# Reordering VectorE and GpSimd in a layer pipeline, with one power over ten columns for two LayerNorms

## The diff under test

The buffers of the mean and variance and of the deviations of r2 and h become halves of one buffer each (mv_2h, rstd_2h). GpSimd fills both halves with one power over ten columns, under one semaphore, where it made two of five; in the first three steps, where r2 is not yet there, and in the last, where h is no more, it covers five. The power stands right behind the addition of be2. One scatter moves from ahead of it to behind it, the power for r1 moves ahead of a scatter, and the last scatter moves behind the power for h2. VectorE takes the moments of h right behind the attention's division and ahead of the router's top 2, and makes the shift of r1 right behind the moments of r1, ahead of the addition into h2 and the moments of h2. The instructions are otherwise those of before.

```diff
         head_mask = sb("head_mask", 128, 128 + H)
-        neg_half = sb("neg_half", 128, NT)
+        neg_half = sb("neg_half", 128, 2 * NT)
         rows = sb("rows", 128, 128)
...
         hkeep = sb("hkeep", 128, B * TP)
-        stats_h, mv_h, rstd_h = sb("stats_h", 128, NT, 9), sb("mv_h", 128, NT, 2), sb("rstd_h", 128, NT)
+        mv_2h, rstd_2h = sb("mv_2h", 128, 2 * NT, 2), sb("rstd_2h", 128, 2 * NT)
+        stats_h, mv_h, rstd_h = sb("stats_h", 128, NT, 9), mv_2h[:, NT:, :], rstd_2h[:, NT:]
         src = sb("src", 128, 2, TP)
...
-        stats_2, mv_2, rstd_2, shift_2 = sb("stats_2", 128, NT, 9), sb("mv_2", 128, NT, 2), sb("rstd_2", 128, NT), sb("shift_2", 128, NT)
+        stats_2, mv_2, rstd_2, shift_2 = sb("stats_2", 128, NT, 9), mv_2h[:, 0:NT, :], rstd_2h[:, 0:NT], sb("shift_2", 128, NT)
         n2 = sb("n2", 128, TP)
...
                 need(pool, used, b)
-                nc.gpsimd.tensor_tensor(rstd[:], mv[:, :, 1], neg_half[:], ALU.pow).then_inc(s[x + "_rstd"], 1)
+                nc.gpsimd.tensor_tensor(rstd[:], mv[:, :, 1], neg_half[:, 0:NT], ALU.pow).then_inc(s[x + "_rstd"], 1)
+
+            def inv_std_2h(i):
+
+                new, old = live(i), live(i - 3)
+                if old:
+                    need(pool, s["r2_moments"], i - 2)
+                    need(pool, s["n2_ready"], i - 3)
+                if new:
+                    need(pool, s["h_moments"], i + 1)
+                    need(pool, s["src_ready"], i)
+                lo, hi = 0 if old else NT, 2 * NT if new else NT
+                if lo < hi:
+                    done = nc.gpsimd.tensor_tensor(rstd_2h[:, lo:hi], mv_2h[:, lo:hi, 1], neg_half[:, lo:hi], ALU.pow)
+                    done.then_inc(s["r2h_rstd"], 1)
...
-                cuts = (3, 3, 7) if isinstance(i, int) and i == B + 2 else (7, 8, 9)
+                cuts = 4 if isinstance(i, int) and i == B + 2 else 8
                 if isinstance(i, int) and i == 1:
...
                     need(pool, s["dest_set"], b + 1)
-                    send(b, 1 - par, 0, cuts[0])
+                    send(b, 1 - par, 0, cuts - 1)
                 b = i - 1
...
                     nc.gpsimd.tensor_tensor(hb, hb, bc(be2_bc), ALU.add).then_inc(s["hb_ready"], 1)
+                inv_std_2h(i)
                 b = i - 5
                 if live(b):
-                    send(b, 1 - par, cuts[0], cuts[1])
-                b = i - 3
-                if live(b):
-
-                    inv_std(b, mv_2, rstd_2, "r2", s["n2_ready"])
-                b = i - 5
-                if live(b):
-
-                    send(b, 1 - par, cuts[1], cuts[2])
-                b = i
-                if live(b):
-
-                    inv_std(b, mv_h, rstd_h, "h", s["src_ready"])
+                    send(b, 1 - par, cuts - 1, cuts)
                 b = i - 3
                 if live(b):
                     need(pool, s["n2_ready"], b + 1)
                     nc.gpsimd.tensor_tensor(t3(n2[:]), t3(n2[:]), bc(g2_bc), ALU.mult).then_inc(s["n2g_ready"], 1)
+                b = i - 1
+                if live(b):
+
+                    inv_std(b, mv_1, rstd_1, "r1", s["n1_ready"])
                 b = i - 5
                 if live(b):
-                    send(b, 1 - par, cuts[2], 10)
-                b = i - 1
-                if live(b):
-
-                    inv_std(b, mv_1, rstd_1, "r1", s["n1_ready"])
+                    send(b, 1 - par, cuts, 9)
                 b = i - 3
                 if live(b):
                     inv_std(b, mv_3, rstd_3, "h2", s["n3_ready"])
+                b = i - 5
+                if live(b):
+
+                    send(b, 1 - par, 9, 10)
...
-                need(dve, s[x + "_rstd"], b + 1)
+                need(dve, s["r2h_rstd"] if x == "r2" else s["r1_rstd"], b + 4 if x == "r2" else b + 1)
                 need(dve, used, b)
...
                     last.then_inc(s["attn_ready"], 1)
+                b = i
+                if live(b):
+
+                    dve.wait_ge(s["consts_ready"], CONSTS)
+                    need(dve, s["h_kept"], b + 1)
+                    moments(b, kept(b), stats_h, mv_h, s["stats_h_done"], s["h_moments"])
                 b = i - 4
...
-                    dve.wait_ge(s["consts_ready"], CONSTS)
-                    need(dve, s["h_kept"], b + 1)
-                    moments(b, kept(b), stats_h, mv_h, s["stats_h_done"], s["h_moments"])
-                b = i
-                if live(b):
-
                     need(dve, s["src_transposed"], b - 1)
-                    normalise(b, [tile(src[:, par, :], t) for t in range(NT)], pair(psA, 0, 1), mv_h, rstd_h, s["h_rstd"], s["src_ready"])
+                    normalise(b, [tile(src[:, par, :], t) for t in range(NT)], pair(psA, 0, 1), mv_h, rstd_h, s["r2h_rstd"], s["src_ready"])
                 b = i - 1
                 if live(b):
                     need(dve, s["proj_done"], b + 1)
                     moments(b, pair(psB, 0, 1, 256), stats_1, mv_1, s["stats_1_done"], s["r1_moments"])
+                b = i - 1
+                if live(b):
+
+                    shift(b, mv_1, rstd_1, shift_1, "r1", s["n1_ready"])
                 b = i - 3
...
                     moments(b, kept(b), stats_3, mv_3, s["stats_3_done"], s["h2_moments"])
-                b = i - 1
-                if live(b):
-
-                    shift(b, mv_1, rstd_1, shift_1, "r1", s["n1_ready"])
                 b = i - 4
```

More of the change, by code:

```diff
@@ L164, in build @@
         NAMES = """first_loaded eps_ready lift_mean lift_step lift_ready fold_done fold_step folded weights_loaded consts_ready setup_pool setup_pe setup_act setup_dve x_loaded_even x_loaded_odd x_transposed xs_ready u_ready h_ready
-            h_transposed h_kept stats_h_done h_moments h_rstd src_ready src_transposed srcT_ready
+            h_transposed h_kept stats_h_done h_moments r2h_rstd src_ready src_transposed srcT_ready
             kv_done k_exp k_act v_ready km_ready q_done q_exp q_act qm_ready kvacc_done kv_masked num_done den_ready z_ready attn_ready
             attn_transposed attnT_ready proj_done stats_1_done r1_moments r1_bias r1_rstd n1_ready n1_transposed
-            x1T_ready ffn1_done hid_ready ffn2_done r2_ready stats_2_done r2_moments r2_bias r2_rstd
+            x1T_ready ffn1_done hid_ready ffn2_done r2_ready stats_2_done r2_moments r2_bias
             n2_ready n2g_ready hb_ready h2_ready stats_3_done h2_moments h2_rstd n3_ready n3_copied n3_transposed xnT_ready
```

## What the kernel has to compute

```python
h = _L0_tok_ref(x, W, b)                 # 16 x 623 x 128, filter with tau from the last position
h = h + _L0_attn_ref(_layernorm(h), ...) # linear attention, LN (r1), FFN 128-512-128, LN (r2)
h = h + _L0_ffn_ref(_layernorm(h), ...)  # top 2 of 8 experts, silu(h1) * h2, fc2, weighted sum

def _layernorm(x, axis=-1, eps=1e-05):
    m = jnp.mean(x, axis=axis, keepdims=True)
    v = jnp.var(x, axis=axis, keepdims=True)
    return (x - m) / jnp.sqrt(v + eps)
```

## The kernel as it stood

| part of the span, us | PE busy | DVE busy | ACT busy | POOL busy | granted clock |
|---|---|---|---|---|---|
| 0 to 60, first loads and steps | 29.44 | 25.74 | 14.74 | 12.68 | 0.90 |
| 60 to 450, the steps | 327.90 | 282.55 | 248.60 | 265.96 | 0.99 |
| 450 to 505, the last steps | 29.63 | 26.34 | 19.41 | 41.31 | 0.69 |
| 505 to 770, the experts | 242.98 | 196.94 | 136.53 | 195.09 | 0.94 |
| 770 to 826, the sums and stores | 0.95 | 27.36 | 1.39 | 5.40 | 0.54 |

### One profiled run, no edit

How to read it: one execution, slowest core, us unless ns; L and a number is a source line. 1 busy time by engine, 2 the same in 40 slices (tenths; PEclk the granted TensorE clock), 3 DMA queues, 4 the chain that set the end, 5 groups by cost and what they waited for, 6 DMA issues and landing times.

```text
span 825.1 us, 17516 instructions
## 1 busy us (share of the span) xinstructions
PE 630.9 (76%) x4777; PEld 576.2 (70%) x4777; DVE 558.9 (68%) x2148; ACT 420.7 (51%) x1014; POOL 520.4 (63%) x572
## 2 busy tenths in 40 slices
PE   2668788888778887888877734399999999999300
PEld 1557587777767777777766533299999999999300
DVE  3355778777787677776766356277777777777365
ACT  1225566667566676567655521155555555555200
POOL 2111035787778877788776777267878777777500
PEclk9979899999999999999999955599999999999755
DMA  4600001111110111110000112323333333332399
GB/s 108 178 19 2 18 20 30 32 41 48 44 38 27 46 47 39 57 37 29 25 22 20 33 32 72 83 76 90 95 94 92 90 90 90 90 95 81 106 366 319
DMA packets 76151, 60.22 MB, mean 73 GB/s; under 512 B 11554, under 2 KB 69684, under 8 KB 76116
## 3 DMA queue, kind: packets, MB, share of 16 engines
q1 hardware_dynamic: 52980, 33.51, 14.9%
q0 software_dynamic: 12416, 21.20, 7.6%
q10 hardware_dynamic: 10720, 5.11, 2.1%
HBM read 32.43 MB, written 27.28 MB: 72 GB/s over the span
## 4 chain that ended last, share of the span: by engine, by line
POOL 37%; issue 19%; DVE 18%; PE 15%; DMA 6%; ACT 3%; SPq 1%; DVEq 1%; POOLq 1%; ACTq 0%
POOL yrows L473 14%; POOL xrows L402 13%; DVE stats L730 4%; DMA fc1T<-yrows 3%; PE psA L1259 3%; PE psB L1259 3%; DVE src L747 3%; PE psC L1270 3%; POOL rstd L390 3%; POOL hkeep L430 2%; POOL rstd_h L390 2%; POOL turns L471 2%; DVE mv L735 2%; DVE stats_h L730 2%; DVE hkeep L875 1%
## 5 line engine op out<-in xcount | busy, mean ns | idle before, releaser
L402 POOL DMA_INDIRECT xrows<-n3x,slot_i x160 | 189.0, 1181 | 49.0 <-issue 47.2
L473 POOL DMA_INDIRECT yrows<-n3x,hidT x164 | 162.6, 991 | 37.8 <-issue 25.8
L660 ACT ACTIVATE n3x<-attn,hidT 128x128 f32<-128x128 f32 x164 | 57.0, 394 | 90.9 <-DVE attn L973 90.9
L990 DVE COPY fc_now<-fc1T 128x512 f32 x164 | 65.4, 440 | 51.5 <-issue 51.4
L390 POOL TENSOR_TENSOR rstd<-mv,neg_half 128x5 f32<-128x5 f32 x48 | 63.4, 1322 | 45.6 <-DVE mv L735 45.2
L1054 PE MATMUL psC<-x1T,w 128*128 128x320 f32 x256 | 88.5, 451 | 0.6 <-ACT x1T L543 0.3
L1259 PE MATMUL psA<-km,fc_now 128*128 128x128 f32 x656 | 88.0, 278 | 0.0
L1259 PE MATMUL psB<-km,fc_now 128*128 128x128 f32 x656 | 87.5, 277 | 0.0
L1270 PE MATMUL psC<-tail,srcT 128*128 128x128 f32 x656 | 86.7, 275 | 0.0
L504 ACT ACTIVATE hidT<-psC,cols 128x320 f32<-128x320 f32 x128 | 64.9, 550 | 40.6 <-PE psC L1054 40.5
L1061 PE MATMUL psC<-w,hidT 128*128 128x128 f32 x640 | 81.9, 275 | 0.0
(11 more groups left out here) (216 smaller groups left out, 1373.6 us busy)
## 6 DMA issues: line engine op xcount, KB each, us to landing
hidT<-xrows SPq DMA_DIRECT2D x164, 65.0 KB
xin<-in_x SPq DMA_DIRECT2D x16, 375.0 KB
hidT<-yrows SPq DMA_DIRECT2D x8, 640.0 KB, 7.8
fc1T<-yrows SPq DMA_DIRECT2D x8, 640.0 KB, 8.6
yrows<-n3x,hidT POOLq DMA_INDIRECT x164
xrows<-n3x,slot_i POOLq DMA_INDIRECT x160, 2.7
out<-src ACTq DMA_DIRECT2D x8, 256.0 KB, 6.9
out<-srcT ACTq DMA_DIRECT2D x8, 256.0 KB, 7.6
```

The lines of the kernel that those rows point to most:

```text
L402: pool.indirect_dma_start(xrows[:, :], bass.IndirectOffsetOnAxis(slot_i[0:n, par, k, t:t + 1], 0), n3x[0:n, par, k, t, :], None, compute_o ...
L473: pool.indirect_dma_start(yrows[:, :], bass.IndirectOffsetOnAxis(xj[:, r, v, D + 1:].bitcast(i32), 0), yj[:, r, v, :], None, compute_op=AL ...
L660: last = nc.scalar.activation(yj[:, r, v, :], y_b[:, 1 - q, v, :], ACT.Copy, scale=xj[:, r, v, D:D + 1])
L990: last = nc.vector.tensor_copy(fc1_now[:, q, v, :], fc1T[:, bass.ds(e * (2 * HID), 2 * HID)])
```

## On the chip

The kernel now needs 6.9% more time.

The changed kernel takes 884.78 us (883.52 to 886.38, 4 runs) where the one before took 827.38 us (827.04 to 829.14, 4 runs): a ratio of 1.069, with a 95% interval of 1.0665 to 1.0716. That is 57 us slower. The profiled execution took 883.90 us.

A forecast was written before the change was run, and what follows sets the result against it. GpSimd, held in nearly all of a 26.2 us step, sets the pace: 24.1 us plus 1.6 to 1.7 gives 25.7, saving 5.5 us over eleven steps, plus about 2 us in the first steps: 820 us, range 811 to 829.

The forecast's parts named there:

- The step that failed: GpSimd, behind the power for h2: the scatter moved there adds 1.42 + 0.21, about 1.6 us.
- at worst 0.3 us a step: If the ten-column power costs 2.4 us or more, that scatter delays every next step about 0.3 us: 831 us.
- the sum: GpSimd's steady step: 7.5 + 3.5 + 13.1 = 24.1 us plus the ten-column power, 25.7 us in all.
- The chain through the power for r2 and h: GpSimd and VectorE in steady steps: earlier moments of h leave one power instead of scatter, power, scatter, wait, power.
- the length of the power: GpSimd's power over ten columns: 1.6 to 1.7 us, estimated between mostly fixed cost and 2.4 us by columns.
- the rest of a step: GpSimd's steady step without the ten-column power: 7.5 + 3.5 + 13.1 = 24.1 us.
- The stretch from the be2 addition to the end of the power: GpSimd, 5.5 us before: said to shorten, with moments of h ready at about 230.3 and one power left.
- the stretch behind it: GpSimd, power to dest, 7.6 us before: r1 work adds about 1.7, a scatter about 1.6, r2's shift 0.2.
- the seven scatters: GpSimd from dest to the end of the be2 addition: issued without a wait for VectorE, 13.1 us.
- the first steps: Steps without scatters, where VectorE waits 1.40 us for the power for h: earlier moments give about 2 us in all.

## Looking back

### Why the prediction was wrong

The main cause: VectorE writes the normalised h2 into a buffer (n3x) out of which the scatters of the sequence two before are still read, and has to wait until the last of ten has landed. The change issues that last scatter behind the power for h2, that is, at the moment at which VectorE is ready to write. In the step shown it lands 4.7 us later (issued at 223.80, VectorE's write at 228.52), and over the execution VectorE waits 65.0 us for such landings where it waited 3.0. With a buffer of its own for the normalised h2, and nothing else undone, the changed kernel took 827.9 us and not 884.8, while the same buffer in the old order changed nothing that can be told from none (823.6 against 826.6 us, ratio 0.9974, 0.9944 to 1.0004). This is shown, not argued.

**The step that failed.** The prediction said that a scatter behind the power for h2 adds what it takes to issue, 1.42 + 0.21, about 1.6 us on GpSimd's own path, and at worst 0.3 us a step, 831 us in all. It counted the time for which GpSimd is held and left out the landing, and with it the one reader-writer conflict between the scatter and VectorE: VectorE's wait for its buffer stood in the sum at nothing, with no reason given, and it took 4.7 us in the step shown. In the trace of before nothing pointed there: the tenth scatter began at 209.43 and n3x was written at 215.09, 5.7 us later, so the landing was hidden and the wait showed as 3.0 us in the whole execution. It could be read from the code, in the line `need(dve, sent[1 - par], 80 * (b - (1 - par)))` ahead of the normalisation: each of the ten scatters of a sequence counts there. With one scatter moved in the otherwise unchanged old order the kernel took 866.8 us, which is 40 of the 57 us by itself.

**What the wait costs beyond itself.** VectorE waited 65.0 us in fourteen steps, 4.7 us in the one shown, and a step got 4.5 us longer (30.66 against 26.16 in the mean of ten). TensorE transposes the same buffer, idled 5.45 us, and made the matmuls of q at a granted clock of 0.54 over 4 us; their median went from 433 to 741 ns. In eight of the sixteen steps one instruction of VectorE (the write of kvm, or qm behind it) was stretched beside GpSimd's addition of be2, about 12 us in all; with the buffer of its own none was, so this too comes with the wait, and what each part costs by itself was not measured. The last five steps lost 14.3 us. Six of these lie in one step, in which the changed kernel leaves six scatters behind the multiplication by g2 and VectorE waited 8.25 us for the landing.

**The chain through the power for r2 and h was right, and the length of the power was not.** The prediction counted 24.1 us for the rest of a step and 1.6 to 1.7 us for the power over ten columns, an estimate between a fixed cost and one by columns. The power took 1.99 us against 1.20 us for five columns, so 0.79 us for five more. That is the other term that was off, by 0.3 to 0.4 us. With the buffer wait taken away the step was 26.12 us: 24.1 + 2.0. The parts agree too: from dest to the end of the be2 addition it took 13.3 us (13.1 in the sum), from the end of the power to the next dest 10.9 us (7.5 + 3.5). So the sum held to within 0.2 us, and with the true length of the power it gives no gain. The stretch from the be2 addition to the end of the power did shrink, from 5.5 to 1.9 us, and GpSimd's wait of 0.7 us for the moments of h is gone from it (moments done at 255.5, power started at 256.5). But the stretch behind it grew by 3.3 us, from 7.6 to 10.9, and the seven scatters by 0.2. The forecast of a gain would have missed for this reason too: the measured time without the wait was 827.9 us, a ratio of 1.0016 (0.9998 to 1.0035) to the kernel before. Nor did the 2 us come that were expected of the first steps: the first row of dest stands at 136.2 to 138.9 us in five traces of the new order and at 136.8 to 137.2 us in three of the old.

**What undoing the one scatter does not show.** With the tenth scatter back ahead of the power for h2, and all else new, the kernel took 864.2 us and not 827. That looks as if most of the loss came from the rest of the change. It did not: the scatter now left at the moment at which the next input (375 KB) was being loaded, and landed after 6.6 us in the steps with a load and after 3.9 us in one behind the last load. With the load issued a little later as well, the kernel took 833.0 us. In the changed kernel as it stands that load matters little: issued later there, it left the time at 885.0 us. The page "DMA: Bandwidth & Descriptors" of the Trainium skill, section "Queues, rings and completion order", says that each DMA engine takes turns between the queues that it has work for, a packet at a time. By that rule a scatter and a load under way together slow each other, and the landing of 6.6 against 3.9 us agrees. Whether the two share the engines or the scatter stands behind the load, no run here tells apart.

The same page, section "Anatomy of one DMA — SWDGE (gpsimd) path", gives a fixed cost of about 2 us for such a DMA, most of it for the confirmation that the last byte has landed. The trace of the changed kernel has a median of 2.5 us (2.3 to 6.1) from issue to landing over the 160 scatters, and about 3.9 us from the start of GpSimd's row to VectorE's write in the steps behind the last load. By either number the landing is longer than the 1.6 us for which GpSimd is held, and that is the number a wait has to be priced with.

### What to carry to other kernels

Before a transfer is moved in an engine's list, look for everything that waits for its landing, the writer that needs its source buffer back above all, and price the move by the time from issue to landing, not by how long the issuing engine is held. A wait that shows almost nothing in the profile can be hidden by a few microseconds of order alone: compare the distance in time between the transfer and the one that waits for it with the landing, and count what is left. And undoing one part is not yet a test of that part where it can run into another transfer; taking the dependence away (here a second buffer, with a control in the old order) separated the causes.

### What was not expected of the hardware

- A power on GpSimd took 1.20 us over 128x5 and 1.99 us over 128x10, so about 0.4 us is fixed and 0.16 us goes with each column, if it goes in a line through these two sizes.
- The landing of one scatter of up to 128 rows took 3.9 us with little else moving (40 GB/s) and 6.6 us beside an input load (91 to 101 GB/s). In the kernel that had the scatter back, it was worth 31 us to issue that load only behind u of VectorE, which begins 9 us later (230.86) than the load had been issued (221.79).
- VectorE was held while GpSimd ran the addition of be2 (1.5 us): in seven of 16 steps of the changed kernel a write of 128x8 (kvm) took 1.26 to 1.95 us and not 0.25 us, and ended less than 0.1 us behind that addition, and in an eighth the qm over 128x640 took 2.85 us and not 0.82 us. The time agrees in every case, but no run moved the addition away to test it.
